# Batch 2 of a graph attention: three low parts moved from VectorE to TensorE and ScalarE

**Profiler page.** The page is one execution under the profiler, slowest core; times in us unless marked ns, Lnnn a source line. Parts: engine busy times, 40 slices in busy tenths (PEclk is TensorE's granted clock), DMA queues, the critical chain, the costliest instruction groups (busy, mean ns, idle before and its releaser), DMA issues.

```text
span 1441.7 us, 19541 instructions
## 1 busy us (share of the span) xinstructions
PE 1400.0 (97%) x7249; PEld 1173.6 (81%) x7249; DVE 1047.8 (73%) x2087; ACT 715.4 (50%) x1124; POOL 46.5 (3%) x45
## 2 busy tenths in 40 slices
PE   7999999999899999999999999999999999999995
PEld 6998899998778777778777778777778777778774
DVE  5799998889647776667776667786666776544666
ACT  5988677877444444433443444343444333443322
POOL 0000000000000000000000000000000000000000
PEclk9999999999999999999999999999999999999998
DMA  6022111111333223343413232433224252001222
GB/s 219 30 88 89 58 46 59 59 45 60 103 73 88 66 59 79 97 118 81 133 49 81 70 106 71 134 97 80 73 74 117 59 146 59 17 13 30 59 55 63
DMA packets 110271, 111.94 MB, mean 78 GB/s; under 512 B 35936, under 2 KB 98144, under 8 KB 108256
## 3 DMA queue, kind: packets, MB, share of 16 engines
q1 hardware_dynamic: 109248, 109.88, 27.0%
q10 hardware_dynamic: 928, 0.79, 0.2%
HBM read 55.06 MB, written 31.46 MB: 60 GB/s over the span
## 4 chain that ended last, share of the span: by engine, by line
PE 86%; DVE 9%; issue 2%; ACT 2%; POOL 0%; POOLq 0%; DVEq 0%; ACTq 0%
PE upper L1140 28%; PE lower L1122 25%; PE lower L1140 18%; PE upper L396 7%; PE upper L353 3%; PE lower L363 2%; DVE logits L615 2%; DVE logits L609 2%; DVE pT_lo L603 1%; ACT logits L486 1%; PE lower L374 1%; PE lower L448 1%; DVE adjT_hi L592 0%; ACT pT_hi L502 0%; PE upper L334 0%
## 5 line engine op out<-in xcount | busy, mean ns | idle before, releaser
L1122 PE MATMUL lower<-adjT_hi,state_hi 128*128 128x512 f32 x768 | 302.7, 394 | 1.8 <-issue 1.8
L1122 PE MATMUL lower<-adjT_hi,state_lo 128*128 128x512 f32 x768 | 302.7, 394 | 0.0
L1415 DVE SCALAR_TENSOR_TENSOR reset<-reset,adj_rows 128x512 f32<-128x512 f32 x96 | 66.4, 692 | 168.6 <-ACT reset L1277 168.6
L1122 PEld LDWEIGHTS lower<-adjT_hi,state_hi 128*128 128x128 f32 x768 | 143.6, 187 | 37.5 <-issue 2.0
L1122 PEld LDWEIGHTS lower<-adjT_hi,state_lo 128*128 128x128 f32 x768 | 143.6, 187 | 35.5
L1241 ACT ACTIVATE aT_hi<-lower 128x512 fp32r<-128x512 f32 x96 | 57.1, 595 | 209.6 <-PE lower L1122 209.6
L1140 PE MATMUL upper<-aT_lo,gate_hi 128*128 128x512 f32 x384 | 151.8, 395 | 0.0
L1140 PE MATMUL upper<-aT_hi,gate_hi 128*128 128x512 f32 x384 | 151.7, 395 | 0.0
L1140 PE MATMUL upper<-aT_hi,gate_lo 128*128 128x512 f32 x384 | 151.7, 395 | 0.0
L1296 ACT ACTIVATE cand<-lower,bias 128x512 f32<-128x512 f32 x96 | 66.1, 689 | 137.8 <-DVE adj_rows L1434 103.7
L1267 ACT ACTIVATE adj_rows<-upper,bias 128x512 f32<-128x512 f32 x96 | 66.1, 688 | 133.1 <-PE upper L1140 130.4
(11 more groups left out here) (147 smaller groups left out, 3182.7 us busy)
## 6 DMA issues: line engine op xcount, KB each, us to landing
state_rows<-late_rows SPq DMA_DIRECT2D x256, 64.0 KB, 2.0
state_rows<-x_rows SPq DMA_DIRECT2D x8, 1024.0 KB, 7.1
adj_rows<-x_turned_rows SPq DMA_DIRECT2D x64, 128.0 KB, 3.4
x_in<-in_x_dram SPq DMA_DIRECT2D x7, 1024.0 KB, 5.6
x_rows<-x_rows SPq DMA_DIRECT2D x7, 1024.0 KB, 6.6
adj_rows<-late_rows SPq DMA_DIRECT2D x112, 64.0 KB, 2.0
out_dram<-x_rows SPq DMA_DIRECT2D x7, 1024.0 KB, 4.5
mixed_rows<-mixed SPq DMA_DIRECT2D x12, 512.0 KB, 2.6
```

Source lines behind the costliest of these rows:

```text
L1122: last = nc.tensor.matmul(lower[q][:, :], w, m, start=(i == 0), stop=(i == len(prods) - 1))
L1415: nc.vector.scalar_tensor_tensor(out=reset[:, o, :], in0=reset[:, o, :], scalar=1.0, in1=hT[s][:, o, half(c)], op0=ALU.add, op1=ALU.mult). ...
```

**Starting point.**

| what | value |
|---|---|
| median of three runs | 1441.34 us (1441.04 to 1443.04) |
| the profiled execution's own time | 1443.46 us |
| its span | 1441.7 us |
| TensorE matmul busy | 1400.0 us (97%) |
| VectorE busy | 1047.8 us (73%) |
| ScalarE busy | 715.4 us (50%) |
| granted clock of TensorE, mean | 0.993 |

**Reference program.**

```python
h = einsum('bnc,cf->bnf', x, W)
s1 = einsum('bnf,f->bn', h, a1); s2 = einsum('bnf,f->bn', h, a2)
e = leaky_relu(s1[:, :, None] + s2[:, None, :], negative_slope=0.2) * adj[None]
att = softmax(e, axis=2)
x = layernorm(x + elu(einsum('bij,bjf->bif', att, h) + beta * h))
...  # second layer: three steps of a gated graph network, residual, layernorm
```

**Change tried.**

`LO_VECTOR` becomes a list by batch: none in batches 0 and 1, tiles 3, 5 and 7 in batch 2, and tiles 1, 3, 4, 5, 6 and 7 in batches 3 to 7. Before, batch 2 had the same six tiles as the later ones. So the low parts of tiles 1, 4 and 6 of batch 2 are taken by two matmuls of TensorE and a copy of ScalarE. The counts that the semaphores are waited for follow from the list.

```diff
--- before.py
+++ after.py
@@ -197,27 +197,23 @@
 
         return it >= 2 or not (isinstance(b, int) and b == 0)
 
-    LO_VECTOR = (1, 3, 4, 5, 6, 7)
-    LO_SCALAR = tuple(t for t in range(NT) if t not in LO_VECTOR)
-
-    LO_FROM = 2
+    LO_VECTOR = [(), (), (3, 5, 7)] + [(1, 3, 4, 5, 6, 7)] * (BATCHES - 3)
 
     def by_vector(b, it):
 
-        return it in LO_VECTOR and not (isinstance(b, int) and b < LO_FROM)
+        return it in LO_VECTOR[b]
 
     def subtracted(b, it):
 
-        if isinstance(b, int) and b < LO_FROM:
-            return NT * b + it + 1
-        return NT * LO_FROM + len(LO_SCALAR) * (b - LO_FROM) + LO_SCALAR.index(it) + 1
+        done = sum(NT - len(tiles) for tiles in LO_VECTOR[:b])
+        return done + sum(t not in LO_VECTOR[b] for t in range(it + 1))
 
     def low_part(b, it):
 
         if it < 0:
             b, it = b - 1, it + NT
         if by_vector(b, it):
-            return pT_lo_vector, len(LO_VECTOR) * (b - LO_FROM) + LO_VECTOR.index(it) + 1
+            return pT_lo_vector, sum(map(len, LO_VECTOR[:b])) + LO_VECTOR[b].index(it) + 1
         return pT_lo_scalar, subtracted(b, it)
 
     FIRST_BANKS = [*prep_bank, shared.lower[0], shared.lower[1]]
```

**Effect.** About level: a run takes 0.19% less time than it did.

The changed kernel takes 1439.7 us (median; 1437.98 to 1440.76), the kernel before 1441.34 us. The ratio is 0.9981, with a 95% interval of 0.9972 to 0.9989: faster, by about 0.2%. The times of each kernel fall in two groups some 2 us apart; 8 of 13 runs of before and 5 of 13 of after lie in the lower one, so the medians differ by only 1.64 us, where the lower groups differ by 3.2 us (medians 1441.24 and 1438.07), the upper ones by 2.9 us (1443.10 and 1440.19) and the profiled executions by 3.09 us (1443.46 and 1440.37).

The account below looks back on a forecast made before the run. The prediction took VectorE's work to bound batch 2: of 3.65 us taken from VectorE, 70% or 2.5 us returns, so 1441.3 - 2.5 = 1438.8 us. The range was 1437.2 to 1441.0 us, to hold 8 times in 10.

Parts of the forecast that it names:

- VectorE sets the pace of batch 2: Batch 2: VectorE, busy 37.71 of 40 us, limits the batch, at 6.04 us a tile against 5.23 us when TensorE limits.
- the leftover of batch 1: Joins, normalising and turning of rows of batch 1, which VectorE carries beside the attention of batch 2.
- VectorE's own time bounds the gain: Batch 2: three subtractions of 1.216 us taken from VectorE, 3.65 us in all, are the smaller bound on the gain.
- TensorE's room: Batch 2 runs 6.5 us over TensorE's pace; less 1.4 us for three pairs of matmuls, at most 5.1 us gain.
- The share that comes back: Batch 2: 70% of VectorE's 3.65 us returns, 2.5 us, as TensorE partly limits and ScalarE waits for TensorE's difference.
- The way to 1444 us: Batch 2: ScalarE's exponentials and copies delayed about 2 us a tile, relief lost, about 1444 us; no separate chance given.
- a lead lasts to the end: After batch 2 TensorE is saturated, so a lead it has gained, 2.5 us, should last to the end.

**Why the prediction was right, and where its size was off.**

The prediction was 1438.8 us, by a gain of 2.5 us, with a range of 1437.2 to 1441.0 us; measured were 1439.7 us. The main cause: in batch 2 VectorE's amount of work is the limit, and the change takes three subtractions from it, each of which holds VectorE for 1.13 us. With the added matmuls and copies kept and three subtractions on constant data given back to VectorE, every later subtraction of batch 2 fell within 0.01 us of where it was in the kernel before, and the kernel took 1442.89 us (ratio 1.0, 0.9991 to 1.0009). With VectorE relieved and nothing added to the other engines it took 1438.35 us (ratio 0.9972, 0.9961 to 0.9984).

- **That VectorE sets the pace of batch 2, because of the leftover of batch 1, was right.** TensorE's waits on VectorE fell from 3.2 and 2.3 us to 1.7 and 0.6 us. With batch 1's leftover cut to slivers and all six subtractions kept, batch 2 became 5.51 us shorter, and TensorE was busy for 9.9 of 10 us at its end. The Trainium skill, Perfetto Trace Analysis, Identifying the Most-Contended Engine, says to take VectorE's occupancy as a fair measure of its limit, and warns that TensorE's matmul busy share is none of its own; the trace agrees on VectorE: it was busy for 37.7 of 40 us before, and less work on it shortened the batch.
- **That VectorE's own time bounds the gain, and not TensorE's room, was right; the bound was put too high.** The prediction took three durations of 1.216 us, 3.65 us. But VectorE's next instruction starts 1.13 us after a subtraction does, so the three take 3.39 us. TensorE's room was put at 6.5 us over its pace; without the leftover 5.51 us came back.
- **The share that comes back, 70% of 3.65 us or 2.5 us, was mis-sized.** By the end of batch 2 the change had saved 3.11 us, 92% of 3.39. With nothing added to TensorE and ScalarE all of the relief came back (3.18 us, for 3.15 us taken from VectorE). The second and third tile moved gave 1.13 and 1.12 us, a whole subtraction each. The first gave 0.87 us, and one wait makes up the difference. TensorE's added pair of matmuls stands ahead of its next turning of probabilities, which came 0.5 us later than in the kernel without the pair; ScalarE's copy of the turned probabilities waited for it, its copies of the next batch's x stand behind that, and VectorE waited 0.25 us for those. This is the only wait of VectorE in batch 2 that the kernel before did not have. The changed kernel's chain shows the way there (start, length, what ran), and VectorE's timeline the wait (in brackets):

```profile
126.22 0.69 PE lower L370 x2
...
129.08 0.89 PE lower L359 x8
...
130.05 0.86 ACT pT_hi L498
...
130.97 0.60 ACT adjT_hi L467
```

```profile
131.59 1.29 DVE L588 TENSOR_TENSOR adjT_hi<-upper,adjT_hi 128x512 fp32r<-128x512 f32 x2 [0.25 <-ACT adjT_hi L467]
```

- **The way to 1444 us, by which ScalarE, held in its order, costs 2 us a tile, did not happen.** With the added work on TensorE and ScalarE and no relief, ScalarE waited 0.9 us in all for TensorE's differences, and no subtraction of VectorE in batch 2 came later by more than 0.01 us: those waits lay in time that VectorE needed anyway.
- **That a lead lasts to the end was right.** From the end of batch 2 to the second layer all six kernels took 213.0 to 213.1 us, and from there to the end of the program 1050.5 to 1050.7 us.
- **That the forecast lies within 0.9 us of the median is in part luck.** Behind the start of batch 2 the change saved 3.1 to 3.2 us, some 0.7 us more than forecast. The medians differ by 1.64 us, less than forecast: the start of the program, ahead of batch 2, varies by some 2 us from run to run, and 8 of 13 runs of the changed kernel lie in the slower of two groups some 2 us apart, but only 5 of 13 of the kernel before. That these groups are made by the start is read from the profiled executions alone. So a gain forecast too small and medians that show too little of it met near 1439 us.

Moving the other three subtractions too shortened batch 2 by only another 0.70 us. From 143 us on TensorE was then busy for 10.00 of 10 us, at 5.64 us a tile of which 0.47 us is the pair of matmuls: after three the limit has nearly changed hands.

**What to carry to other kernels.**

Split a job between two routes by stage and not once for the whole kernel: where an engine carries leftover work of the stage before, give it fewer jobs there. What an engine's relief is worth is read from that stage: here it was the engine's saved time, less one wait of 0.25 us, until the pace of the engine that takes over was reached (5.64 us a tile). Take the saved time from start to start (1.13 us a subtraction here) and not from the duration (1.22 us). For a change of some 3 us in 1440, measure between two marks inside the trace; of two kernels with the same load on VectorE they agreed to 0.01 us inside batch 2, and of all six to 0.16 us over the 213 us behind it, where whole executions spread by some 3 us.

**What the runs showed of the hardware that was not expected.**

VectorE's instructions overlap a little: a subtraction of 128x1024 lasts 1.22 us, but the next instruction starts 1.13 us after it. A subtraction cut to a sliver lasts 0.16 us and the next starts 0.08 us after it.

The start of one and the same program varies by some 2 us, ahead of anything the change touches, and TensorE's granted clock has a large part in it. VectorE's addition of the diagonal with which batch 2 begins lies at 122.87 us in the profile of before, and at 120.94 and 121.17 us in those of two kernels whose work is the same up to there. Windows of 2 us of the changed kernel (where it is at 123.19 us), and then of the kernel with VectorE's relief alone (121.17 us); the third number from the end is the clock:

```profile
14.00:16.00 2.00, 2.00 (x6) 1.53 (x5) 0.00 (x0) 0.00 (x0) 0.00 (x0) 0.50 1.02 403
...
28.00:30.00 2.00, 2.00 (x10) 1.81 (x9) 0.85 (x1) 1.55 (x3) 0.00 (x0) 0.50 0.63 80
```

```profile
14.00:16.00 2.00, 2.00 (x11) 1.60 (x10) 0.00 (x0) 0.60 (x1) 0.00 (x0) 1.00 0.98 393
...
28.00:30.00 2.00, 1.67 (x16) 1.47 (x14) 1.31 (x5) 1.85 (x4) 0.00 (x0) 1.00 0.81 134
```

Both had half clock in 24 to 26 us (0.50), after a stretch in which TensorE did almost nothing (0.00 of 2 us busy in 22 to 24 us, 0.07 in 20 to 22 us). Ahead of 14 us TensorE had waited for VectorE's first low parts, 1.57 us in the one and 1.54 us in the other, and yet one went on at half clock and the other at full. The 24 matmuls that follow took 6.27 us in the one and 4.73 us in the other, 1.54 of the 2.02 us between the two. In the profile of the kernel before, the same matmuls ran at full clock (4.72 us), and the half clock came in 26 to 28 and 36 to 38 us (0.50). The windows that lie within one level show 0.50 or 1.00, 1.2 or 2.4 GHz. The Trainium skill, TensorE: Matmul & The Clock Gate, Part 1, gives these as the two states that one sees, and the trace agrees. Why the level differs between two runs of the same instructions isn't shown by these runs.
